# Embedding tower: the first eight interaction steps with two samples per matmul, the last layer 1 in two column tiles

## Chip, core and metric

The kernel runs on one core of one Trainium2 chip. The metric is the device time of one execution in microseconds; before the change it is 114.37 us, the median of 3 runs (113.25 to 114.45).

## The reference

512 samples, each with 26 embedding rows of 128 numbers, gathered from 26 tables by id, and one dense row. All 27 rows of a sample are multiplied with each other, the 351 products above the diagonal and the dense row go through three layers.

```python
e = jnp.stack([tbl_0[ids[:, 0]], ..., tbl_25[ids[:, 25]]], axis=1)
combined = jnp.concatenate([e, r_dense_x[:, None, :]], axis=1)      # 512 x 27 x 128
interact = jnp.einsum('bfd,bgd->bfg', combined, combined)
z = interact[:, _TRIU_I, _TRIU_J]                                    # 512 x 351
h = jnp.concatenate([z, r_dense_x], axis=1)                          # 512 x 479
h = jnp.maximum(h @ W_top1 + b_top1, 0.0)                            # 512
h = jnp.maximum(h @ W_top2 + b_top2, 0.0)                            # 256
y = h @ W_top3                                                       # 1
```

## The kernel before

**Embeddings.** `emb` holds 512 samples of 32 slots, 27 of them used, with the 128 numbers of a row on the partitions. Ten small tables (the "hot" ones) are not gathered: a one-hot mask made by VectorE (L290) is multiplied with a high and a low part of the table on TensorE (L427, L431), and ScalarE copies the result into `emb` (L359). This takes until about 54 us. The other 16 features are fetched by 64 gathers of GpSimd (L266), 128 rows each; TensorE transposes them (L442) and ScalarE copies them into `emb` (L364).

**Interaction.** The work on the gathered rows is cut into 18 steps: 0 to 14 have 4 gathers (32 samples), step 15 has 2, steps 16 and 17 one. In a step four samples are a group, and each sample is one matmul (L455) with its 32 slots as weights and its 27 as moving columns. The four samples of a group write the four partition quarters of one PSUM bank of `p_z`, so the array works in four column tiles of 32. Three banks are used in turn: step k waits for the merge of step k - 3. In the trace each float32 matmul of the program is two matmuls, each with its weight load, so a full step is 64. A merge on VectorE copies 14 of the 27 columns (L305) and lays the other 13 over them where the mask `second_sb` says so (L307), so that each product is kept once. When all samples of a block are merged, eight copies on VectorE and eight on ScalarE (L201) move them to `z`, laid out for layer 1.

**Layers.** There are six blocks of 128, 128, 128, 64, 32 and 32 samples. Layer 1 (L474) and layer 2 (L492) put 64 of the 128 output rows in each of two column tiles, in the last block 32 in each of four (`TILES`). Layer 3 is L500. Layer 1 of block n needs both halves of its copies to `z` and the two halves of the activation (L315, L372) of block n - 2.

**Order.** The order on TensorE, VectorE and ScalarE comes from `plan()`: a list of jobs with an engine, a time, what they need and an earliest time, from which the next job is taken greedily by start and then by the longest remaining chain. Where the plan sees TensorE idle for long enough, it puts in `fill` matmuls on blank data (L509). The plan also has a model of how many instructions TensorE can be given (`FETCH_RATE`, `FETCH_AHEAD`). GpSimd's gathers and SyncE's loads have an order of their own; `second_sb` and then the weights are loaded behind the last hot table.

Of the kernel before, what the change touches and what calls it, by code (L numbers as in the profile page):

```python
# [37 lines left out]
GROUP = 4  # L38

# [9 lines left out]
TILES = [2] * (BLOCKS - 1) + [4]  # L49
# [22 lines left out]
def step_groups(k):  # L72
    return range(STEP_AT[k] * SAMPLES // GROUP, STEP_AT[k + 1] * SAMPLES // GROUP)

GROUPS_MAX = max(len(step_groups(k)) for k in range(STEPS))

# [22 lines left out]
def tower(nc, table, gather_ids, hot_tables, hot_ids, x_t, x_rows, second, w1, w2, b2, w3, out):  # L100
    with ExitStack() as ctx:
# [28 lines left out]
        merged = sb("merged", [P, B // GROUP, MERGED], F32)  # L130
        second_sb = sb("second_sb", [P, GROUPS_MAX, HALF], I32)
# [54 lines left out]
        def step_columns(k, first, end):  # L186

            count = len(step_groups(k))
            return p_z[:, k % Z_RING, 0:count * SLOTS].rearrange("p (g c) -> p g c", g=count)[:, :, first:end]

        def step_merged(k, end):

            return merged[:, step_groups(k)[0]:step_groups(k).stop, 0:end]

        def copy_to_z(copy, n, s, signal):

            first, end = BLOCK_AT[n] // GROUP, BLOCK_AT[n + 1] // GROUP
            for j in range(4):
                dst = z[32 * j:32 * j + SLOTS, 0:columns(j), first * GROUP:end * GROUP]
                dst = dst.rearrange("p t (g s) -> p g t s", s=GROUP)  # L200
                last = copy(dst[:, :, :, s], merged[32 * s:32 * s + SLOTS, first:end, j * CQ:j * CQ + columns(j)])  # L201
            last.then_inc(signal, 1)
# [68 lines left out]
        def _(dve):  # L271
# [30 lines left out]
            def merge(k):  # L302

                dve.wait_ge(inter_done, k + 1)
                nc.vector.tensor_copy(step_merged(k, MERGED), step_columns(k, 0, MERGED)).then_inc(first_copied, 1)  # L305
                dve.wait_ge(first_copied, k + 1)
                nc.vector.copy_predicated(step_merged(k, HALF), second_sb[:, 0:len(step_groups(k))],  # L307
                                          step_columns(k, MERGED, SLOTS)).then_inc(second_merged, 1)
# [107 lines left out]
        def _(pe):  # L416
# [28 lines left out]
            def interact(k):  # L445
# [7 lines left out]
                for i, g in enumerate(step_groups(k)):  # L453
                    for s in range(GROUP):
                        last = nc.tensor.matmul(p_z[PAD * s:PAD * s + PAD, k % Z_RING, i * SLOTS:(i + 1) * SLOTS],  # L455
                                                emb[:, g * GROUP + s, :], emb[:, g * GROUP + s, 0:SLOTS],
                                                start=True, stop=True)
                last.then_inc(inter_done, 1)

            def layer1(n):  # L460
# [9 lines left out]
                rows = P // TILES[n]  # L470
# [7 lines left out]
            def layer2(n):  # L478
# [9 lines left out]
                rows = P // TILES[n]  # L488
# [48 lines left out]
LAYER1_TIME = {(128, 2): 3.5, (64, 2): 2.3, (32, 2): 2.3, (32, 4): 1.1}  # L537
# [8 lines left out]
def jobs():  # L546
# [20 lines left out]
    for k in range(STEPS):  # L567
# [3 lines left out]
        job(pe, 0.14 * n, [("t_copy", k), ("hot_copy", NH - 1), ("x_copy",), ("merge", k - Z_RING)], "interact", k, count=32 * n)  # L571
        job(dve, 0.22 + 0.1 * n, [("interact", k)], "merge", k)
    for n in range(BLOCKS):
# [4 lines left out]
        for s in HIGH_QUADRANTS:  # L578
            job(act, 0.76 + 0.007 * size, merges, "spread_act", n, s)
        job(pe, LAYER1_TIME[size, TILES[n]], [("spread", n, LOW_QUADRANTS[-1]), ("spread_act", n, HIGH_QUADRANTS[-1]),  # L580
            ("layer1_low", n - L_RING), ("layer1_high", n - L_RING), ("interact", STEPS - 1) if n == BLOCKS - 2 else ("hot_copy", NH - 1)], "layer1", n, count=64 * TILES[n])
        job(dve, 0.15 + 0.0042 * size, [("layer1", n), ("layer2", n - L_RING)], "layer1_low", n)
        job(act, 0.18 + 0.0034 * size, [("layer1", n), ("layer2", n - L_RING)], "layer1_high", n)
        job(pe, LAYER1_TIME[size, TILES[n]] / 2, [("layer1_low", n), ("layer1_high", n), ("layer3", n - 1) if n < BLOCKS - 1 else ("t_copy", STEPS - T_RING), ("y_out", y_of(n) - 1) if n < BLOCKS - 1 else None], "layer2", n, count=32 * TILES[n])
# [119 lines left out]
```

## Time and profile before

| | |
|---|---|
| median of 3 runs | 114.37 us (113.25 to 114.45) |
| the profiled execution | 113.93 us, span 112.1 us |
| TensorE matmuls | 98.6 us busy, 1980 matmuls |
| VectorE, ScalarE, GpSimd | 70.6, 61.8, 66.2 us busy |
| interaction matmuls L455 | 15.0 us busy, 1024 |
| layer 1 matmuls L474 | 16.8 us busy, 448 |

The span is the time between the first and the last instruction in the trace; the execution's own time has 1.8 us around it. A matmul's own duration (200 ns for L455) is from reading its operand to its end, and matmuls overlap, so the pace of a group is its length over its count. "issue" as the cause of idle time means that the engine waited for nothing that the profile shows.

### The profile page before, as it was taken

The page shows a single profiled execution, that of the slowest core. Times are in us where ns is not written, and L with a number is a line of the kernel's source. Part 1 is how long each engine was busy: PE and PEld are TensorE (multiplying, and loading weights), DVE is VectorE, ACT ScalarE, POOL GpSimd, SP SyncE. Part 2 cuts the span into 40 slices and gives each one's busy share as a digit, 9 for nine tenths or more (in the row PEclk, how much of TensorE's full clock was granted, in tenths as well). Part 3 has the DMA queues.
Part 4 walks back from the last instruction along what each step waited for, and adds up shares of the span by engine and source line. Part 5 has one row for each costly group of instructions (what it writes and reads, how often), then busy time and mean ns, then how long its engine had stood idle before and what let it go on. Part 6 is the DMA issues. An engine that isn't in the chain of part 4 may idle for free.

```text
span 112.1 us, 4542 instructions
## 1 busy us (share of the span) xinstructions
PE 98.6 (88%) x1980; PEld 79.3 (71%) x1980; DVE 70.6 (63%) x201; ACT 61.8 (55%) x130; POOL 66.2 (59%) x72
## 2 busy tenths in 40 slices
PE   5999699999999999969776659999999999897292
PEld 2446488888888878848555639998977978796280
DVE  5579999999999999970147718532184084681010
ACT  5067798674599966132505527733269179874022
POOL 3377777777777777786777677777777600000000
PEclk9999999999999999999999669999999999999965
DMA  2799976968878669893122112211222100000000
GB/s 69 230 274 398 322 249 202 319 202 194 333 232 270 244 175 183 200 359 92 47 75 54 47 53 66 63 53 47 64 59 53 53 26 6 0 6 6 0 6 1
DMA packets 6189, 14.94 MB, mean 133 GB/s; under 512 B 2021, under 2 KB 2021, under 8 KB 6027
## 3 DMA queue, kind: packets, MB, share of 16 engines
q1 hardware_dynamic: 3978, 10.20, 29.5%
q0 software_dynamic: 2048, 4.20, 12.9%
q8 instruction: 15, 0.25, 0.9%
q10 hardware_dynamic: 144, 0.26, 0.6%
q14 instruction: 4, 0.03, 0.1%
HBM read 14.65 MB, written 0.00 MB: 131 GB/s over the span
## 4 chain that ended last, share of the span: by engine, by line
PE 69%; DMA 12%; issue 9%; POOL 4%; DVE 3%; ACT 1%; ACTq 0%
PE p L474 15%; PE p_z L455 13%; PE p L431 12%; PE p L427 12%; DMA gathered<-in_table,row_ids 12%; PE p_t L442 8%; PE p L492 7%; POOL gathered L266 4%; DVE emb L273 2%; PE p L500 1%; PE p_t L492 1%; ACT emb L359 1%; PE p_t L500 0%; ACT h L383 0%; DVE blank L272 0%
## 5 line engine op out<-in xcount | busy, mean ns | idle before, releaser
L266 POOL DMA_INDIRECT gathered<-in_table,row_ids x64 | 65.3, 1021 | 22.2 <-issue 18.0
L427 PE MATMUL p<-mask,high 128*128 128x512 f32 x86 | 34.4, 400 | 0.0
L431 PE MATMUL p<-mask,low 128*128 128x512 f32 x86 | 33.8, 393 | 0.1
L290 DVE TENSOR_SCALAR mask<-hot_shifted 128x512 fp32r<-128x512 f32 x86 | 32.0, 432 | 1.9 <-ACT hot_shifted L344 1.9
L455 PE MATMUL p_z<-emb 128*32 128x27 f32 x1024 | 15.0, 200 | 5.2 <-issue 4.3
L201 ACT COPY z<-merged 27x128 f32<-27x128 f32 (+3 forms) x48 | 15.6, 324 | 6.2 <-DVE merged L307 5.6
L431 PEld LDWEIGHTS p<-mask,low 128*128 128x128 f32 x86 | 16.2, 188 | 3.9 <-DVE low L299 0.8
L474 PE MATMUL p<-z,w_sb 128*64 128x128 f32 (+3 forms) x448 | 16.8, 238 | 2.3 <-issue 2.1
L427 PEld LDWEIGHTS p<-mask,high 128*128 128x128 f32 x86 | 16.2, 188 | 3.2
L455 PEld LDWEIGHTS p_z<-emb 128*32 128x32 f32 x1024 | 12.4, 114 | 8.5 <-issue 6.4
L474 PEld LDWEIGHTS p<-z,w_sb 128*64 128x64 f32 (+1 forms) x448 | 15.7, 129 | 3.0 <-issue 2.5
L305 DVE COPY merged<-p_z 128x112 f32<-128x112 f32 (+2 forms) x18 | 4.7, 261 | 18.3 <-PE p_z L455 17.9
L359 ACT COPY emb<-p 128x512 f32<-128x512 f32 x10 | 11.3, 1127 | 9.0 <-PE p L431 9.0
L355 ACT CAST high<-tab 128x512 fp32r<-128x512 f32 (+1 forms) x20 | 12.2, 663 | 4.1 <-DMA tab<-in_hot_table 4.0
L299 DVE TENSOR_TENSOR low<-tab,high 128x512 fp32r<-128x512 f32 (+1 forms) x20 | 14.4, 718 | 0.0
L364 ACT COPY emb<-p_t 128x512 f32<-128x512 f32 (+2 forms) x18 | 9.7, 538 | 7.7 <-PE p_t L442 7.6
L442 PE MATMUL p_t<-identity,gathered 128*128 128x128 f32 x64 | 11.1, 293 | 1.8 <-DMA gathered<-in_table,row_ids 1.8
L201 DVE COPY z<-merged 27x128 f32<-27x128 f32 (+3 forms) x48 | 11.8, 245 | 0.9
L315 DVE TENSOR_SCALAR h<-p 64x512 f32<-64x512 f32 (+2 forms) x6 | 3.0, 505 | 13.2 <-PE p L474 12.9
L442 PEld LDWEIGHTS p_t<-identity,gathered 128*128 128x128 f32 x64 | 7.4, 145 | 4.7 <-issue 2.1
L344 ACT ACTIVATE hot_shifted<-hot_raw,chunk_row 128x512 f32<-128x512 int32 x10 | 7.3, 730 | 4.1 <-DMA hot_raw<-in_hot_ids 4.1
L492 PE MATMUL p<-h,w_sb 128*64 128x128 f32 (+2 forms) x160 | 8.8, 263 | 0.7 <-issue 0.7
(32 smaller groups left out, 43.1 us busy)
## 6 DMA issues: line engine op xcount, KB each, us to landing
tab<-in_hot_table SPq DMA_DIRECT2D x6, 512.0 KB, 5.3
hot_raw<-in_hot_ids SPq DMA_DIRECT2D x10, 256.0 KB, 5.3
tab<-in_hot_table SPq DMA_DIRECT2D x3, 640.0 KB, 4.2
gathered<-in_table,row_ids POOLq DMA_INDIRECT x64, 4.0
w_sb<-in_w SPq DMA_DIRECT2D x1, 1024.0 KB
w_sb<-in_w SPq DMA_DIRECT2D x1, 512.0 KB
tab<-in_hot_table ACTq DMA_DIRECT2D x1, 256.0 KB, 3.0
tab<-in_hot_table SPq DMA_DIRECT2D x1, 256.0 KB, 4.6
```

The source lines that it names most:

```text
L201: last = copy(dst[:, :, :, s], merged[32 * s:32 * s + SLOTS, first:end, j * CQ:j * CQ + columns(j)])
L266: nc.gpsimd.indirect_dma_start(gathered[:, g % G_RING, :], None, table, bass.IndirectOffsetOnAxis(row_ids[:, g:g + 1], 0)).then_inc(gather ...
L290: nc.vector.tensor_scalar(mask[:, m % MASK_RING, :], hot_shifted[:, e % TABLE_RING, :], float(-c), None, ALU.is_equal).then_inc(mask_ready, 1)
L299: nc.vector.tensor_tensor(low[:, slot, half(e, h)], tab[:, slot, half(e, h)], high[:, slot, half(e, h)], ALU.subtract).then_inc(low_ready, 1)
L355: nc.scalar.copy(high[:, e % TABLE_RING, half(e, h)], tab[:, e % TABLE_RING, half(e, h)]).then_inc(high_ready, 1)
L359: nc.scalar.copy(emb[:, :, NG + e], p_1[:, e % 2, :]).then_inc(hot_copied, 1)
L427: nc.tensor.matmul(p_1[:, e % 2, :], high[:, slot, c * D:(c + 1) * D], mask[:, m % MASK_RING, :], start=(c == 0), stop=False)
L431: last = nc.tensor.matmul(p_1[:, e % 2, :], low[:, slot, c * D:(c + 1) * D], mask[:, m % MASK_RING, :], start=False, stop=(c == HC[e] - 1))
L442: last = nc.tensor.transpose(p_t[:, k % T_RING, i * P:(i + 1) * P], gathered[:, g % G_RING, :], identity[:])
L455: last = nc.tensor.matmul(p_z[PAD * s:PAD * s + PAD, k % Z_RING, i * SLOTS:(i + 1) * SLOTS], emb[:, g * GROUP + s, :], emb[:, g * GROUP + ...
L474: last = nc.tensor.matmul(l1_columns(n, c, c + 1)[i:i + rows, 0], w1_sb[:, t, c * P + i:c * P + i + rows], z[:, t, BLOCK_AT[n]:BLOCK_AT[n ...
L492: last = nc.tensor.matmul(l2_columns(n, m)[i:i + rows], w2_sb[:, c, m * P + i:m * P + i + rows], h1[:, n % L_RING, c, 0:block_samples(n)], ...
```

## The change

The first eight steps (samples 0 to 255, the first two blocks) take two samples per matmul: the 64 slots of two neighbours as weights, their 2 x 27 slots as moving columns. The output has 64 rows and 54 columns, of which the two diagonal parts of 32 x 27 are used. Two such matmuls fill a bank's partitions, in two column tiles of 64. A step has half the matmuls; the merge copies both column halves, from `p_z` to the new `merged_pairs`, and the copies into `z` pick the diagonal parts. `second` is twice as large. Layer 1 of the last block is in two tiles, layer 2 of it stays in four. The plan gets other times and counts for the paired steps and for this layer, so the order moves too.

```diff
 GROUP = 4
+PAIR = 2
+PAIRED_STEPS = 8
...
-TILES = [2] * (BLOCKS - 1) + [4]
+TILES1 = [2] * BLOCKS
+TILES2 = [2] * (BLOCKS - 1) + [4]
...
 GROUPS_MAX = max(len(step_groups(k)) for k in range(STEPS))
+
+
+PAIRED_GROUPS = step_groups(PAIRED_STEPS).start
...
-        merged = sb("merged", [P, B // GROUP, MERGED], F32)
-        second_sb = sb("second_sb", [P, GROUPS_MAX, HALF], I32)
+        merged_pairs = sb("merged_pairs", [P, PAIRED_GROUPS, PAIR, MERGED], F32)
+        merged = sb("merged", [P, B // GROUP - PAIRED_GROUPS, MERGED], F32)
+        second_sb = sb("second_sb", [P, GROUPS_MAX, PAIR, HALF], I32)
...
         def step_columns(k, first, end):
 
             count = len(step_groups(k))
+            if k < PAIRED_STEPS:
+                both = p_z[:, k % Z_RING, 0:count * PAIR * SLOTS].rearrange("p (g s c) -> p g s c", g=count, s=PAIR)
+                return both[:, :, :, first:end]
             return p_z[:, k % Z_RING, 0:count * SLOTS].rearrange("p (g c) -> p g c", g=count)[:, :, first:end]
 
         def step_merged(k, end):
 
-            return merged[:, step_groups(k)[0]:step_groups(k).stop, 0:end]
+            if k < PAIRED_STEPS:
+                return merged_pairs[:, step_groups(k).start:step_groups(k).stop, :, 0:end]
+            return merged[:, step_groups(k).start - PAIRED_GROUPS:step_groups(k).stop - PAIRED_GROUPS, 0:end]
+
+        def step_second(k):
+
+            if k < PAIRED_STEPS:
+                return second_sb[:, 0:len(step_groups(k))]
+            return second_sb[:, 0:len(step_groups(k)), 0]
 
         def copy_to_z(copy, n, s, signal):
 
             first, end = BLOCK_AT[n] // GROUP, BLOCK_AT[n + 1] // GROUP
+            if end <= PAIRED_GROUPS:
+                source = merged_pairs[32 * s:32 * s + SLOTS, first:end, s % PAIR]
+            else:
+                source = merged[32 * s:32 * s + SLOTS, first - PAIRED_GROUPS:end - PAIRED_GROUPS]
             for j in range(4):
                 dst = z[32 * j:32 * j + SLOTS, 0:columns(j), first * GROUP:end * GROUP]
                 dst = dst.rearrange("p t (g s) -> p g t s", s=GROUP)
-                last = copy(dst[:, :, :, s], merged[32 * s:32 * s + SLOTS, first:end, j * CQ:j * CQ + columns(j)])
+                last = copy(dst[:, :, :, s], source[:, :, j * CQ:j * CQ + columns(j)])
...
                 dve.wait_ge(inter_done, k + 1)
                 nc.vector.tensor_copy(step_merged(k, MERGED), step_columns(k, 0, MERGED)).then_inc(first_copied, 1)
                 dve.wait_ge(first_copied, k + 1)
-                nc.vector.copy_predicated(step_merged(k, HALF), second_sb[:, 0:len(step_groups(k))],
+                nc.vector.copy_predicated(step_merged(k, HALF), step_second(k),
                                           step_columns(k, MERGED, SLOTS)).then_inc(second_merged, 1)
...
                 if k >= Z_RING:
                     pe.wait_ge(second_merged, k - Z_RING + 1)
                 pe.wait_ge(t_copied, k + 1)
-                for i, g in enumerate(step_groups(k)):
-                    for s in range(GROUP):
-                        last = nc.tensor.matmul(p_z[PAD * s:PAD * s + PAD, k % Z_RING, i * SLOTS:(i + 1) * SLOTS],
-                                                emb[:, g * GROUP + s, :], emb[:, g * GROUP + s, 0:SLOTS],
-                                                start=True, stop=True)
+                if k < PAIRED_STEPS:
+                    w = PAIR * SLOTS
+                    for i, g in enumerate(step_groups(k)):
+                        for half in range(2):
+                            first = g * GROUP + half * PAIR
+                            last = nc.tensor.matmul(p_z[64 * half:64 * half + 64, k % Z_RING, i * w:(i + 1) * w],
+                                                    emb[:, first:first + PAIR, :], emb[:, first:first + PAIR, 0:SLOTS],
+                                                    start=True, stop=True)
+                else:
+                    for i, g in enumerate(step_groups(k)):
+                        for s in range(GROUP):
+                            last = nc.tensor.matmul(p_z[PAD * s:PAD * s + PAD, k % Z_RING, i * SLOTS:(i + 1) * SLOTS],
+                                                    emb[:, g * GROUP + s, :], emb[:, g * GROUP + s, 0:SLOTS],
+                                                    start=True, stop=True)
                 last.then_inc(inter_done, 1)
...
-                rows = P // TILES[n]
+                rows = P // TILES1[n]
                 for c in range(C1):
                     for t in range(CQ):
                         for i in range(0, P, rows):
@@ -485,7 +516,7 @@
...
-                rows = P // TILES[n]
+                rows = P // TILES2[n]
...
@@ -568,8 +599,9 @@
         n = len(step_gathers(k))
         job(pe, 0.125 * n, [("t_copy", k - T_RING)], "transpose", k, at=landing(STEP_AT[k + 1]), count=2 * n)
         job(act, 0.17 + 0.11 * n, [("transpose", k)], "t_copy", k)
-        job(pe, 0.14 * n, [("t_copy", k), ("hot_copy", NH - 1), ("x_copy",), ("merge", k - Z_RING)], "interact", k, count=32 * n)
-        job(dve, 0.22 + 0.1 * n, [("interact", k)], "merge", k)
+        paired = k < PAIRED_STEPS
+        job(pe, (0.24 if paired else 0.14) * n, [("t_copy", k), ("hot_copy", NH - 1), ("x_copy",), ("merge", k - Z_RING)], "interact", k, count=(16 if paired else 32) * n)
+        job(dve, 0.22 + (0.145 if paired else 0.1) * n, [("interact", k)], "merge", k)
...
             if q >= MERGED:
-                second[:, p, :, q - MERGED] = 1
+                second[:, p, :, :, q - MERGED] = 1
```

TensorE's order, where the interaction begins. Before, behind the last hot matmul (`p_z<-emb` is the interaction, `p_t` the transposes, `p<-z,w_sb` layer 1; a program matmul is two in the trace):

```order
L455 MATMUL p_z<-emb 32x27 x224
L442 MATMUL p_t<-identity,gathered 128x128 x4
L455 MATMUL p_z<-emb 32x27 x32
L442 MATMUL p_t<-identity,gathered 128x128 x4
L455 MATMUL p_z<-emb 32x27 x32
L474 MATMUL p<-z,w_sb 64x128 x32
L442 MATMUL p_t<-identity,gathered 128x128 x4
L455 MATMUL p_z<-emb 32x27 x32
L474 MATMUL p<-z,w_sb 64x128 x32
```

Of the change:

```order
L480 MATMUL p_z<-emb 64x54 x112
L464 MATMUL p_t<-identity,gathered 128x128 x4
L480 MATMUL p_z<-emb 64x54 x16
L464 MATMUL p_t<-identity,gathered 128x128 x4
L486 MATMUL p_z<-emb 32x27 x64
L505 MATMUL p<-z,w_sb 64x128 x32
L464 MATMUL p_t<-identity,gathered 128x128 x4
L505 MATMUL p<-z,w_sb 64x128 x32
L464 MATMUL p_t<-identity,gathered 128x128 x4
```

The first eight steps, 224 + 32 matmuls, are 112 + 16. Step 9 comes ahead of the first layer 1 block, where it stood behind it.

TensorE's order around the third layer 1 block (`p<-h,w_sb` with 64 rows is layer 2, with one row layer 3). Before, from step 11:

```order
L455 MATMUL p_z<-emb 32x27 x32
L442 MATMUL p_t<-identity,gathered 128x128 x4
L500 MATMUL p<-h,w_sb 1x128 x2
L492 MATMUL p<-h,w_sb 64x128 x16
L455 MATMUL p_z<-emb 32x27 x32
L442 MATMUL p_t<-identity,gathered 128x128 x4
L474 MATMUL p<-z,w_sb 64x128 x32
L455 MATMUL p_z<-emb 32x27 x32
```

Of the change, from step 11:

```order
L486 MATMUL p_z<-emb 32x27 x32
L531 MATMUL p<-h,w_sb 1x128 x2
L523 MATMUL p<-h,w_sb 64x128 x16
L464 MATMUL p_t<-identity,gathered 128x128 x4
L540 MATMUL p_z<-blank 128x512 x5
L505 MATMUL p<-z,w_sb 64x128 x32
L464 MATMUL p_t<-identity,gathered 128x128 x4
L486 MATMUL p_z<-emb 32x27 x32
```

Step 12 and transpose group 13 stood ahead of layer 1 and now stand behind it; five filler matmuls come in.

TensorE's order at the end. Before, from step 16 on:

```order
L455 MATMUL p_z<-emb 32x27 x8
L500 MATMUL p<-h,w_sb 1x128 x2
L455 MATMUL p_z<-emb 32x27 x8
L474 MATMUL p<-z,w_sb 64x32 x32
L492 MATMUL p<-h,w_sb 64x64 x16
L474 MATMUL p<-z,w_sb 32x32 x64
L500 MATMUL p<-h,w_sb 1x64 x2
L492 MATMUL p<-h,w_sb 64x32 x16
L492 MATMUL p_t<-h,w_sb 32x32 x32
L500 MATMUL p<-h,w_sb 1x32 x2
```

Of the change:

```order
L486 MATMUL p_z<-emb 32x27 x48
L464 MATMUL p_t<-identity,gathered 128x128 x2
L531 MATMUL p<-h,w_sb 1x128 x2
L523 MATMUL p<-h,w_sb 64x64 x16
L486 MATMUL p_z<-emb 32x27 x16
L505 MATMUL p<-z,w_sb 64x32 x32
L531 MATMUL p<-h,w_sb 1x64 x2
L505 MATMUL p<-z,w_sb 64x32 x32
L523 MATMUL p<-h,w_sb 64x32 x16
L523 MATMUL p_t<-h,w_sb 32x32 x32
L531 MATMUL p<-h,w_sb 1x32 x2
```

Steps 14 and 15 and the last two transposes are together, and layer 2 of block 3 comes ahead of layer 1 of block 4. The last layer 1 has 32 matmuls of 64 rows for 64 of 32.

## Rows read from the trace of the kernel before

**Rows 1.** Page: busy us, share, instructions; DMA queue: packets, MB, share.

```profile
PE 98.6 (88%) x1980; PEld 79.3 (71%) x1980; DVE 70.6 (63%) x201; ACT 61.8 (55%) x130; POOL 66.2 (59%) x72
...
q8 instruction: 15, 0.25, 0.9%
```

**Rows 2.** PE timeline, first interaction steps: start, length, operation, [idle before <-cause].

```profile
54.70 3.52 PE L455 MATMUL p_z<-emb 128*32 128x27 f32 x236 [0.67 <-ACT emb L359]
58.97 1.84 PE L455 MATMUL p_z<-emb 128*32 128x27 f32 x127 [0.76 <-issue]
62.64 1.36 PE L455 MATMUL p_z<-emb 128*32 128x27 f32 x85 [1.83 <-issue]
63.92 1.12 PE L442 MATMUL p_t<-identity,gathered 128*128 128x128 f32 x4
64.97 0.75 PE L455 MATMUL p_z<-emb 128*32 128x27 f32 x38
66.94 0.44 PE L455 MATMUL p_z<-emb 128*32 128x27 f32 x26 [1.22 <-issue]
```

**Rows 3.** PE timeline, the last blocks.

```profile
97.62 0.31 PE L455 MATMUL p_z<-emb 128*32 128x27 f32 x11 [0.48 <-issue]
...
102.23 0.80 PE L492 MATMUL p<-h,w_sb 128*64 128x64 f32 x19 [0.73 <-issue]
102.96 1.13 PE L474 MATMUL p<-z,w_sb 128*32 128x32 f32 x108
106.16 0.35 PE L474 MATMUL p<-z,w_sb 128*32 128x32 f32 x18 [2.08 <-issue]
...
106.64 1.53 PE L492 MATMUL p<-h,w_sb 128*64 128x32 f32 x32
108.11 1.08 PE L492 MATMUL p_t<-h,w_sb 128*32 128x32 f32 x64
```

**Rows 4.** PE timeline, groups that run unbroken, by shape.

```profile
73.02 0.79 PE L455 MATMUL p_z<-emb 128*32 128x27 f32 x64
73.75 3.71 PE L474 MATMUL p<-z,w_sb 128*64 128x128 f32 x64
...
94.75 2.08 PE L474 MATMUL p<-z,w_sb 128*64 128x64 f32 x64
...
99.04 2.06 PE L474 MATMUL p<-z,w_sb 128*64 128x32 f32 x64
```

**Rows 5.** Groups by form: count, busy us, mean ns, idle before.

```profile
L305 DVE COPY merged<-p_z 128x112 f32<-128x112 f32 x15 | 4.1, 274 | 17.5 <-PE p_z L455 17.3
...
L509 PE MATMUL p_z<-blank 128*128 128x512 bf16 x12 | 2.8, 379 | 0.0
...
L305 DVE COPY merged<-p_z 128x28 f32<-128x28 f32 x2 | 0.4, 188 | 0.2
```

**Rows 6.** Tile second_sb: the merges that read it, durations ns min/median/max, first and last start.

```profile
L307 DVE COPY_PREDICATED merged<-second_sb,p_z x18: 189/282/292, 55.9 to 99.3; 128x104 f32<-128x104 int32 x15, 128x26 f32<-128x26 int32 x2, 128x52 f32<-128x52 int32 x1
```

**Rows 7.** PE timeline, around the third layer 1 block.

```profile
80.64 0.98 PE L455 MATMUL p_z<-emb 128*32 128x27 f32 x64
81.55 0.66 PE L442 MATMUL p_t<-identity,gathered 128*128 128x128 f32 x4
...
86.21 3.71 PE L474 MATMUL p<-z,w_sb 128*64 128x128 f32 x64
```

**Rows 8.** ScalarE timeline, copies into z: 128 samples, then 32.

```profile
82.85 3.26 ACT L201 COPY z<-merged 27x128 f32<-27x128 f32 x8
...
99.52 2.00 ACT L201 COPY z<-merged 27x32 f32<-27x32 f32 x8 [0.63 <-DVE merged L307]
```

**Rows 9.** Windows: length; busy of PE, PEld, DVE, ACT, POOL; granted clock; DMA.

```profile
62.60:69.00 6.40, 5.14 (x225) 4.34 (x226) 2.80 (x11) 2.21 (x5) 4.88 (x6) 0.73 0.22 58
106.20:112.10 5.90, 3.70 (x128) 3.03 (x128) 0.28 (x1) 1.58 (x7) 0.00 (x0) 0.58 0.01 3
```

**Rows 10.** GpSimd timeline: the last gather of table rows.

```profile
88.27 0.94 POOL L266 DMA_INDIRECT gathered<-in_table,row_ids  x1 [0.30 <-issue]
```

More of the change, by code:

```diff
@@ L536 @@
 FETCH_RATE, FETCH_AHEAD = 72.0, 350
-LAYER1_TIME = {(128, 2): 3.5, (64, 2): 2.3, (32, 2): 2.3, (32, 4): 1.1}
+LAYER_TIME = {(128, 2): 3.5, (64, 2): 2.3, (32, 2): 2.3, (32, 4): 1.1}
 def landing(gathers):
@@ L579, in jobs @@
             job(act, 0.76 + 0.007 * size, merges, "spread_act", n, s)
-        job(pe, LAYER1_TIME[size, TILES[n]], [("spread", n, LOW_QUADRANTS[-1]), ("spread_act", n, HIGH_QUADRANTS[-1]),
-            ("layer1_low", n - L_RING), ("layer1_high", n - L_RING), ("interact", STEPS - 1) if n == BLOCKS - 2 else ("hot_copy", NH - 1)], "layer1", n, count=64 * TILES[n])
+        job(pe, LAYER_TIME[size, TILES1[n]], [("spread", n, LOW_QUADRANTS[-1]), ("spread_act", n, HIGH_QUADRANTS[-1]),
+            ("layer1_low", n - L_RING), ("layer1_high", n - L_RING), ("interact", STEPS - 1) if n == BLOCKS - 2 else ("hot_copy", NH - 1)], "layer1", n, count=64 * TILES1[n])
         job(dve, 0.15 + 0.0042 * size, [("layer1", n), ("layer2", n - L_RING)], "layer1_low", n)
         job(act, 0.18 + 0.0034 * size, [("layer1", n), ("layer2", n - L_RING)], "layer1_high", n)
-        job(pe, LAYER1_TIME[size, TILES[n]] / 2, [("layer1_low", n), ("layer1_high", n), ("layer3", n - 1) if n < BLOCKS - 1 else ("t_copy", STEPS - T_RING), ("y_out", y_of(n) - 1) if n < BLOCKS - 1 else None], "layer2", n, count=32 * TILES[n])
+        job(pe, LAYER_TIME[size, TILES2[n]] / 2, [("layer1_low", n), ("layer1_high", n), ("layer3", n - 1) if n < BLOCKS - 1 else ("t_copy", STEPS - T_RING), ("y_out", y_of(n) - 1) if n < BLOCKS - 1 else None], "layer2", n, count=32 * TILES2[n])
         job(act, 0.36 + 0.0018 * size, [("layer2", n), ("layer3", n - L_RING)], "layer2_out", n)
@@ L662 @@
     x_rows = np.zeros((4, PAD, CQ, B), np.float32)
-    second = np.zeros((4, PAD, GROUPS_MAX, HALF), np.int32)
+    second = np.zeros((4, PAD, GROUPS_MAX, PAIR, HALF), np.int32)
     pair = {}
@@ L687 @@
         "x_rows": x_rows,
-        "second": second.reshape(P, GROUPS_MAX, HALF),
+        "second": second.reshape(P, GROUPS_MAX, PAIR, HALF),
         "w1": w1.reshape(P, CQ, H1),
```

## The prediction

> **What bounds the kernel now.** I read the page first: TensorE is busy for 98.6 of 112.1 us [rows 1], so what it does and why it stops decides. Then its timeline from 54.70 us, where the hot features are done and the interaction starts. The reader should look at the brackets [rows 2, 3]. Six times the engine stops with the cause "issue", that is, nothing in the profile holds it: no semaphore, no data. The stops are 0.76, 1.83, 1.22, 0.48, 0.73 and 2.08 us, 7.10 us together. Count the matmuls between them: from 58.97 it does 127 and stops, from 62.64 it does 85 + 4 + 38 = 127 and stops, from 102.23 it does 19 + 108 = 127 and stops. Each matmul has its weight load, so a stop comes after every block of about 254 instructions, and only when they are short. The page has one row of the "instruction" kind with 15 packets [rows 1], and 1980 matmuls / 127 is 15.6: one packet carries one such block. So TensorE runs out of instructions. The restarts show how fast blocks come when asked for back to back: 58.97 to 62.64 is 3.67 us, to 66.94 is 4.30; 97.62 to 102.23 is 4.61, to 106.16 is 3.93. The block that becomes usable at 58.97 was asked for 127 matmuls before, 109 after 54.70, and at the pace of that row (3.52 us for 236) this is 56.3: 2.7 us. I take 4.0 us per block, between the mean of the four, 4.13, and that of all five, 3.84, and keep 3.0 and 4.6 for the range.
>
> The gathers do not bind here: the last is issued at 88.27 [rows 10], and the work on its data comes after 97 us. VectorE and ScalarE have idle time all through the stretch.
>
> **The change, part by part.**
>
> *Paired steps, TensorE.* Eight steps of 32 calls become 16, so 64 matmuls become 32. Now the 512 take from 54.70 to 67.38, 12.68 us; without the three stops (3.81) and the transposes between (1.12) 7.75 us are left, 0.97 per step [rows 2]. The new form, 64 output rows by 54 columns, isn't in the trace. The nearest rows are layer 1 with the same two column tiles: 64 columns 2.08 us for 64, 32 columns 2.06, 128 columns 3.71 [rows 4], or 32.5, 32.2 and 58 ns each. Between 32 and 64 columns the time is flat, and 54 lies between; I take 32.3 ns, 1.03 us per step and 1.07 with the handover. The bounds are 0.78 us (54/128 of 58 ns, as if there were no flat part) and 1.86 us (58 ns). Eight steps: 8.56 us, **+0.8 us**.
>
> Against this stands a row: in four tiles 64 matmuls run in 0.79 us, 12 ns each [rows 4], far faster than in two. If a call is paid by its columns over the tiles that share the work, a pair has twice the columns and half the tiles, and a step takes twice 0.79, 1.6 us. I keep 1.07, since between 32 and 64 columns nothing is paid by the column; 1.6 is rival A.
>
> The Trainium skill's "TensorEngine Tiling (Array Packing)", section "Performance Considerations", has both readings. It gives column tiling a factor of 2 for a width of up to 64 and of 4 up to 32, which is rival A's rule and speaks against the change. It also says that a matmul of one column takes as long as one of about 60, with which the flat rows agree (32.2 and 32.5 ns).
>
> *The stops.* I count matmuls from 54.70; blocks end after 109, 236, 363 and every 127 on. In the new order, steps 0 to 6 and a transpose group of 4 make 228, so 236 falls 8 into step 7, at 54.70 + 7 x 1.07 + 0.6 + 0.26 = 63.05. Block 109 ends in step 3, near 58.4, 4.6 us before: no stop. Then come 24 more of step 7 (0.8), a transpose group (0.6), step 8 (0.8) and 35 of step 9 (0.45): 363 is reached 2.65 us after 236, and waits **1.35 us**. Layer 1 blocks at 3.71 us for 64 never outrun the loader. The next short block is 998 to 1125: 37 matmuls of layer 1 of block 3 (1.2), step 14 (0.8), 26 of step 15 (0.3), 2.3 us: a stop of **1.7 us**. The one after spans about 4.4 us, the next (layer 1 of block 5 in two tiles) about 4.05: none. So 7.10 us of stops become 3.05, **-4.05 us**.
>
> *Last layer 1.* 128 matmuls in four tiles take 1.13 + 0.35 us without the stop [rows 3]; 64 in two tiles with 32 columns take 2.06 [rows 4]: **+0.6 us**. The stop of 2.08 us that goes with it is counted above.
>
> *Merges.* Twice the columns: the copy goes from 274 ns at 112 columns and 188 at 28 [rows 5], 1.02 ns a column, to 0.39 us at 224; the predicated copy from 282 at 104 and 189 at 26 [rows 6] to 0.41 at 208. A merge goes from 0.59 to about 0.84 us, under the 1.07 us of a step, with three p_z buffers between: nothing on the path. The copies into z read another stride with as many elements. The mask load doubles to 104 KB, among the loads issued before the interaction begins; the first merge is at 55.9 us [rows 6]. Without this cover, 0.25 us a step, 2 us.
>
> *The order.* The planner moves step 12 and transpose 13 behind the third layer 1 block. After step 11 the chain to that block is the merge (0.59), ScalarE's eight copies (3.26, [rows 8]) and two handovers, 3.95 us. Now TensorE fills this with layer 3, layer 2 (32 at 58 ns, 1.86), step 12, and two transpose groups, and starts at 86.21 with nothing lost; step 11 began at 80.64 [rows 7]. In the new order it has layer 3, layer 2 and one transpose group, 3.0 us, then five filler matmuls (2.8 / 12 = 0.23 each, [rows 5]) of 1.15 us: 4.15 us, of which **1.15 are lost**. Layer 1 of block 3 comes 2.9 us after step 13, with a chain of a merge and about 2.4 us of copies (between 3.26 and 2.00, [rows 8]): 0.2 lost. Layer 1 of block 4 follows ScalarE's copy for transpose 17 (0.3) and 2.0 us of copies [rows 8], against 2.0 us of TensorE work: 0.4. With 0.1 for block 5, **+1.85 us** of waits that are not there now.
>
> *The clock.* The granted clock is 0.73 in the mean over 62.6 to 69.0 and 0.58 over the end [rows 9]: parts of both are at 1.2 and not 2.4 GHz, each time behind the longer stops. At the lower level four transposes take 1.12 us where they take 0.66 [rows 2, 7]; layer 2 of block 4 takes 1.53 and not 1.03, of block 5 1.08 and not 0.67 (by 10.5 ns each, from 108 in 1.13) [rows 3, 4]. With the longest stops gone I expect the full clock: **-1.35 us**.
>
> *Sum.* -4.05 + 0.8 + 0.6 + 1.85 - 1.35 = -2.15 us. The profiled execution took 113.93 us with a span of 112.1, so its like is 111.8. The median of the runs is 0.44 above it; between the two I forecast 112.0 us.
>
> **The rivals.**
>
> *A, the pair costs double* (slower). A step takes 1.6 us: 8 x 0.53 = 4.2 us more, of which the stop at 363 gives back 0.4. That is 115.8 us. It decides from 1.34 us per step, 42 ns a matmul, where the gain is gone. For it is the fall from 12 to 32 ns; against it the flat rows at the same tiles.
>
> *B, the clock still falls or the blocks come late.* Stops of 1.4 and 1.7 us and a filler stretch may be enough, and 1.35 us is lost again: 113.4. With blocks at 4.6 us the two stops grow by 1.2 together and two short ones of 0.75 together come: 113.95. The seen spread of 3.67 to 4.61 speaks for it.
>
> *C, more is won.* At 3.0 us per block the two stops shrink to 0.35 and 0.7: 110.0. Or the pair costs 0.8 us a step: 2.2 us less, 0.3 back: 110.1. The 2.7 us of the first block speaks for it.
>
> *D, nothing is won*, since the stops are not instruction supply. Then +0.8 + 0.6 + 1.85 are paid and the stops stay, the low clock too: 112.0 + 4.05 + 1.35 is 117.4. The three equal counts of 127 are against it.
>
> **How the numbers follow.** The forecast (110.8 to 113.2) has 0.50, C 0.18, B 0.21, A 0.09, D 0.02. A measurement of this kernel tells about 1% from no change, so "same" is 113.2 to 115.5. Faster: the forecast and C and a little of B, 0.71. Same: the rest of B, 0.18. Slower: A and D, 0.11. The range of 8 in 10 goes from C's bound, 110.0, to 114.4, past B, and leaves A and D out.
>
> **What would show it.** Right: a timeline with two "issue" stops of 1 to 2 us on TensorE, near 66 us and in step 15, 127 matmuls apart in count; 32 paired matmuls in about 1.05 us; the chain waiting for ScalarE's copies ahead of the third layer 1 block; full clock at the end. Wrong: paired steps over 1.3 us, stops that stay though the counts fall, merges that end later than the next step, or a granted clock as low at the end as before.

## The result, and the profile after

The changed kernel takes 109.31 us, the median of 4 runs (108.99 to 109.35); the kernel before 114.35 (113.25 to 114.45). The ratio is 0.959, with a 95% interval of 0.953 to 0.965: 4.1% faster. I had forecast 112.0 with a range of 110.0 to 114.4. The direction was right and the size was not: 5.0 us were won where I expected 2.4, and the time lies under the range. Some kernels have runs over 1.5% longer than their fastest, at a lower granted clock; the ratios leave these out, the medians and the ranges in brackets don't.

The page of the profiled execution (108.99 us, span 107.1), its part 1, TensorE's granted clock in 40 slices (9 is 90% or more of full speed), and the instruction packets:

```profile
PE 99.9 (93%) x1665; PEld 80.4 (75%) x1665; DVE 72.3 (68%) x201; ACT 62.7 (59%) x130; POOL 66.0 (62%) x72
...
PEclk9999999999999999999999999999999999999999
...
q8 instruction: 13, 0.21, 0.8%
```

315 matmuls fewer and two packets fewer than in [rows 1]. TensorE is busy for longer in a shorter span, and is at the upper clock level throughout, where [rows 9] had 0.73 and 0.58 in two stretches.

TensorE's timeline of the same execution, to be laid beside [rows 2, 3, 7] (start, length, operation, count, idle before):

```profile
54.82 6.74 PE L480 MATMUL p_z<-emb 128*64 128x54 f32 x224 [0.67 <-ACT emb L381]
61.49 0.66 PE L464 MATMUL p_t<-identity,gathered 128*128 128x128 f32 x4
62.08 1.14 PE L480 MATMUL p_z<-emb 128*64 128x54 f32 x32
63.15 0.66 PE L464 MATMUL p_t<-identity,gathered 128*128 128x128 f32 x4
63.74 1.88 PE L486 MATMUL p_z<-emb 128*32 128x27 f32 x128
65.58 3.71 PE L505 MATMUL p<-z,w_sb 128*64 128x128 f32 x64
...
79.96 0.66 PE L464 MATMUL p_t<-identity,gathered 128*128 128x128 f32 x4
80.45 1.24 PE L540 MATMUL p_z<-blank 128*128 128x512 bf16 x5
81.64 3.75 PE L505 MATMUL p<-z,w_sb 128*64 128x128 f32 x64
...
90.97 2.09 PE L505 MATMUL p<-z,w_sb 128*64 128x64 f32 x64 [0.38 <-issue]
92.98 0.95 PE L486 MATMUL p_z<-emb 128*32 128x27 f32 x82
95.01 0.32 PE L486 MATMUL p_z<-emb 128*32 128x27 f32 x14 [1.07 <-issue]
...
98.18 2.06 PE L505 MATMUL p<-z,w_sb 128*64 128x32 f32 x64 [0.49 <-ACT z L223]
100.17 0.38 PE L531 MATMUL p<-h,w_sb 128*1 128x64 f32 x4
100.74 2.06 PE L505 MATMUL p<-z,w_sb 128*64 128x32 f32 x64 [0.18 <-issue]
102.59 1.13 PE L523 MATMUL p<-h,w_sb 128*64 128x32 f32 x32
103.66 0.76 PE L523 MATMUL p_t<-h,w_sb 128*32 128x32 f32 x64
```

Three things are to be seen. The first eight steps and the two behind them run from 54.82 to 65.58 without a stop; the one that I had put into step 9 isn't there. One stop for instructions is left, 1.07 us at 95.01, in step 15, where I had put 1.7. The brackets of 0.38 and 0.18 also say "issue", but they aren't stops for instructions: ScalarE's copies, which these layer 1 blocks wait for, end just ahead of them:

```profile
78.33 3.21 ACT L223 COPY z<-merged 27x128 f32<-27x128 f32 x8 [0.85 <-DVE merged L329]
...
88.47 2.40 ACT L223 COPY z<-merged 27x64 f32<-27x64 f32 x8 [1.02 <-DVE merged L329]
...
98.65 1.99 ACT L223 COPY z<-merged 27x32 f32<-27x32 f32 x8
```

These are rows of ScalarE's timeline. They end at 81.54, 90.87 and 100.64; layer 1 starts at 81.64, 90.97 and 100.74. Ahead of the third layer 1 block the transposes end at 80.62 (79.96 + 0.66), and the filler lies in the 1.02 us from there to 81.64. So the waits for copies are 1.02, 0.38, 0.49 and 0.18, 2.1 us together.

The groups by form, with the new shapes (count, busy us, mean ns, idle before):

```profile
L480 PE MATMUL p_z<-emb 128*64 128x54 f32 x256 | 7.9, 223 | 0.7 <-ACT emb L381 0.7
...
L329 DVE COPY_PREDICATED merged_pairs<-second_sb,p_z 128x208 f32<-128x208 int32 x8 | 3.3, 413 | 0.3
L327 DVE COPY merged_pairs<-p_z 128x224 f32<-128x224 f32 x8 | 3.1, 388 | 6.2 <-PE p_z L480 5.9
```

The merges cost 0.39 and 0.41 us, as worked out, and TensorE never waits for one in this trace.

### The profile page after: what moved, and what is told of

Same layout as the page of the kernel before. It is cut to its first block, busy times and chain, and to the rows that moved or that the text cites. A ratio compares the mean times of both kernels' runs of the same rounds, so it can differ in the third digit from the quotient of the medians.

```text
span 107.1 us, 3912 instructions
## 1 busy us (share of the span) xinstructions
PE 99.9 (93%) x1665; PEld 80.4 (75%) x1665; DVE 72.3 (68%) x201; ACT 62.7 (59%) x130; POOL 66.0 (62%) x72
## 3 DMA queue, kind: packets, MB, share of 16 engines
q1 hardware_dynamic: 3978, 10.25, 29.4%
## 4 chain that ended last, share of the span: by engine, by line
PE 46%; POOL 27%; issue 11%; DMA 8%; ACT 4%; DVE 3%; ACTq 0%
POOL gathered L288 27%; PE p L505 16%; DMA gathered<-in_table,row_ids 8%; PE p_z L480 7%; PE p L523 6%; PE p_z L486 6%; PE p_t L464 5%; DVE emb L295 2%; ACT z L223 2%; PE p L453 1%; PE p L449 1%; PE p L531 1%; PE p_z L540 1%; ACT emb L381 1%; PE p_t L523 1%
## 5 line engine op out<-in xcount | busy, mean ns | idle before, releaser
L505 PE MATMUL p<-z,w_sb 128*64 128x128 f32 (+2 forms) x384 | 17.4, 248 | 1.1 <-issue 0.6
L505 PEld LDWEIGHTS p<-z,w_sb 128*64 128x64 f32 x384 | 16.4, 137 | 2.1 <-issue 1.5
L464 PE MATMUL p_t<-identity,gathered 128*128 128x128 f32 x64 | 10.2, 281 | 0.9 <-DMA gathered<-in_table,row_ids 0.9
L223 ACT COPY z<-merged 27x32 f32<-27x32 f32 (+3 forms) x32 | 9.2, 288 | 2.3 <-DVE merged L329 1.9
L223 ACT COPY z<-merged_pairs 27x128 f32<-27x128 f32 (+1 forms) x16 | 6.3, 394 | 5.5 <-DVE merged_pairs L329 5.3
L480 PE MATMUL p_z<-emb 128*64 128x54 f32 x256 | 7.9, 223 | 0.7 <-ACT emb L381 0.7
L480 PEld LDWEIGHTS p_z<-emb 128*64 128x64 f32 x256 | 7.6, 138 | 1.1 <-ACT emb L381 0.9
L523 PE MATMUL p<-h,w_sb 128*64 128x128 f32 (+2 forms) x160 | 8.2, 255 | 0.0
L394 ACT ACTIVATE h<-p 64x512 f32<-64x512 f32 (+2 forms) x6 | 2.7, 450 | 9.3 <-PE p L505 9.3
```

The costliest lines, as they stand in the source:

```text
L223: last = copy(dst[:, :, :, s], source[:, :, j * CQ:j * CQ + columns(j)])
L464: last = nc.tensor.transpose(p_t[:, k % T_RING, i * P:(i + 1) * P], gathered[:, g % G_RING, :], identity[:])
L480: last = nc.tensor.matmul(p_z[64 * half:64 * half + 64, k % Z_RING, i * w:(i + 1) * w], emb[:, first:first + PAIR, :], emb[:, first:first ...
L505: last = nc.tensor.matmul(l1_columns(n, c, c + 1)[i:i + rows, 0], w1_sb[:, t, c * P + i:c * P + i + rows], z[:, t, BLOCK_AT[n]:BLOCK_AT[n ...
L523: last = nc.tensor.matmul(l2_columns(n, m)[i:i + rows], w2_sb[:, c, m * P + i:m * P + i + rows], h1[:, n % L_RING, c, 0:block_samples(n)], ...
```

## The experiments

The theory, S: TensorE is supplied with instructions in blocks, one per 127 matmuls, at fixed counts, and what the change wins is the stops at these blocks. Against it: the stops are waits for something else, or they only move. After the first four runs a second question was open, why the stops shrank more than forecast. The four experiments from "The supply by itself" on were run twice each and are read mainly by their traces.

**Layer 1 back in four tiles, in the changed kernel.**

```diff
-                rows = P // TILES1[n]
+                rows = P // TILES2[n]
```

> The changed kernel in its own order, with layer 1 of the last block back in four column tiles (128 matmuls in the trace, not 64). Theory S (a stop comes when 127 matmuls pass faster than a block of instructions arrives, and the old stop of 2.08 us stood in this layer): the layer's own time falls by 0.6 us, but a stop of about 1.7 us comes back in it, so about 110.3 us, 1.0 above the changed kernel's 109.3. Rival N (that stop was owed to the three before it and is gone once the pairs have removed them): no stop in the layer, 108.7 us.

110.22 us (110.03 to 112.63, 4 runs), ratio to the kernel before 0.965 (0.954 to 0.976). Its TensorE timeline, in step 9 and at the end:

```profile
64.99 0.45 PE L486 MATMUL p_z<-emb 128*32 128x27 f32 x32 [0.35 <-issue]
...
100.63 1.04 PE L505 MATMUL p<-z,w_sb 128*32 128x32 f32 x99 [0.19 <-issue]
102.25 0.45 PE L505 MATMUL p<-z,w_sb 128*32 128x32 f32 x29 [0.58 <-issue]
...
104.38 0.19 PE L531 MATMUL p<-h,w_sb 128*1 128x32 f32 x1
105.97 0.25 PE L531 MATMUL p<-h,w_sb 128*1 128x32 f32 x3 [1.40 <-issue]
```

0.9 us slower by the medians (the intervals of the two ratios overlap), as S has it, but in two parts: 0.58 in the layer, and 1.40 at the next block, which now falls into layer 3. From 102.25 to 105.97 there are 29 + 32 + 64 + 1 = 126 matmuls. The more short matmuls ahead, the more stops. The first row is of interest later: up to there the program is the changed kernel's, and the stop that its trace doesn't have is here, 0.35 us long.

**Only the last layer 1 in two tiles, in the kernel before.**

```diff
-                rows = P // TILES[n]
+                rows = P // 2
```

> The kernel before in its own order, with layer 1 of the last block in two tiles and nothing else. Theory S: the stop of 2.08 us in that layer goes to under 0.3, the layer costs 0.6 more: about 112.8 us against 114.35. Rival N: the stop only moves behind the layer, 114.9 us.

111.73 us (110.99 to 112.53, 4 runs), ratio 0.977 (0.965 to 0.989). The timeline where [rows 3] had the stops of 0.73 and 2.08:

```profile
103.02 0.74 PE L492 MATMUL p<-h,w_sb 128*64 128x64 f32 x18 [0.45 <-issue]
...
103.62 2.03 PE L474 MATMUL p<-z,w_sb 128*64 128x32 f32 x63
...
105.90 1.12 PE L492 MATMUL p<-h,w_sb 128*64 128x32 f32 x32
106.96 0.76 PE L492 MATMUL p_t<-h,w_sb 128*32 128x32 f32 x64
```

The stop of 2.08 us is gone. It won 2.6 us by the ratio, with an interval of 1.3 to 4.0 that holds the 1.6 forecast. The trace shows a gain that the forecast left out: the clock stays up behind the layer, and layer 2 takes 1.12 and 0.76 us where [rows 3] has 1.53 and 1.08. Fewer instructions and a slower layer make a faster kernel.

**The changed kernel in the order of the kernel before.** The planner's costs are put back, the kernel's steps are not:

```diff
-        paired = k < PAIRED_STEPS
+        paired = False
...
-        job(pe, LAYER_TIME[size, TILES1[n]], [("spread", n, LOW_QUADRANTS[-1]), ("spread_act", n, HIGH_QUADRANTS[-1]),
+        job(pe, LAYER_TIME[size, TILES2[n]], [("spread", n, LOW_QUADRANTS[-1]), ("spread_act", n, HIGH_QUADRANTS[-1]),
```

(and the count of that job)

> The changed kernel with the order of the kernel before on all three engines. If the waits ahead of the layer 1 blocks 2, 3 and 4 are as costly as I put them (1.15 + 0.2 + 0.4 us), they go: about 107.5 us. If the time they take is lost elsewhere in the old order (a stop for instructions takes their place, since step 12 and its 64 matmuls then come sooner), 109.0 to 109.5 us.

107.51 us (107.32 to 107.67, 4 runs), ratio 0.942 (0.934 to 0.950), 1.8 us under the changed kernel. **And the kernel before in the order of the changed one:**

```diff
-        job(pe, 0.14 * n, [("t_copy", k), ("hot_copy", NH - 1), ("x_copy",), ("merge", k - Z_RING)], "interact", k, count=32 * n)
-        job(dve, 0.22 + 0.1 * n, [("interact", k)], "merge", k)
+        paired = k < 8
+        job(pe, (0.24 if paired else 0.14) * n, [("t_copy", k), ("hot_copy", NH - 1), ("x_copy",), ("merge", k - Z_RING)], "interact", k, count=(16 if paired else 32) * n)
+        job(dve, 0.22 + (0.145 if paired else 0.1) * n, [("interact", k)], "merge", k)
```

(and the last layer 1 with the cost and count of two tiles)

> The kernel before with the order of the changed kernel on all three engines, its steps and tiles as before. Order costs here what it costs there, 1.7 to 2.1 us: 116.3 us. If stops for instructions hide the waits, 114.5 us.

116.13 us (114.66 to 120.81, 12 runs), ratio 1.019 (1.011 to 1.026), 2.1 us. The order costs 1.8 us in the one kernel and 2.1 in the other, near my 1.85 us, but what it costs isn't the waits for copies alone. In the kernel before the new order puts steps 8 and 9 together, 128 short matmuls, and a new stop for instructions comes into them (its trace is of the longest of the 12 runs):

```profile
72.35 0.65 PE L455 MATMUL p_z<-emb 128*32 128x27 f32 x32 [1.09 <-issue]
```

In the changed kernel the old order gives TensorE step 12 to do while ScalarE copies, and it then waits for something new. Its timeline:

```profile
79.85 0.76 PE L486 MATMUL p_z<-emb 128*32 128x27 f32 x64
81.86 0.66 PE L464 MATMUL p_t<-identity,gathered 128*128 128x128 f32 x4 [1.26 <-DMA gathered<-in_table,row_ids]
...
98.05 0.74 PE L523 MATMUL p<-h,w_sb 128*64 128x64 f32 x18 [0.73 <-issue]
```

The 2.1 us of waits for copies are gone and 1.26 us for a gather have come; two more waits for gathers, 0.76 and 0.54 us, lie ahead of the interaction. From the first interaction matmul to the last of the kernel the two traces differ by 1.15 us (50.22 and 49.07); another 0.52 us of the 1.7 between these two executions lie ahead of it (54.82 and 54.30). Those aren't the order's: with the changed kernel's own order the interaction begins at 54.42 and 54.30 in two other traces (layer 1 in four tiles, and no filler). In this order the gathers are the next bound.

**Filler away**, in the changed kernel and its order:

```diff
-                if what == "fill":
+                if what == "fill" and i[0] == 0:
```

> The changed kernel in its own order without the five filler matmuls ahead of the third layer 1 block. I put the wait there at 0.95 us and the filler's end 0.2 us behind it. Filler hidden in the wait: 109.1 us, the same as with it. If the filler is what holds the block: 108.1 us. If the clock falls without it: 110 us or more.

108.82 us (108.41 to 109.57, 4 runs), ratio 0.954 (0.943 to 0.966): between two of the three answers, and its interval holds the changed kernel's ratio. The timeline has the wait bare, 1.05 us, with the clock at 1.0; ahead of it, as in the run with layer 1 in four tiles, step 9 has a stop:

```profile
64.88 0.45 PE L486 MATMUL p_z<-emb 128*32 128x27 f32 x32 [0.37 <-issue]
...
79.59 0.66 PE L464 MATMUL p_t<-identity,gathered 128*128 128x128 f32 x4
81.29 3.72 PE L505 MATMUL p<-z,w_sb 128*64 128x128 f32 x64 [1.05 <-issue]
```

From the start of the transposes to the start of layer 1 it is 1.70 us here and 1.68 with the filler. So the filler is hidden, and the wait is what costs.

**Block boundaries moved by 36 matmuls**, in the changed kernel with the old order: the warm-up does the same columns in four times as many instructions.

```diff
-            for i in range(WARM):
-                nc.tensor.matmul(p_2[:], blank[:, 0:P], blank[:], start=True, stop=True)
+            for i in range(4 * WARM):
+                nc.tensor.matmul(p_2[:, 0:128], blank[:, 0:P], blank[:, 0:128], start=True, stop=True)
```

> The changed kernel in the order of the kernel before, with the 12 warm-up matmuls of 512 columns cut into 48 of 128: the same columns, 72 more instructions ahead of everything. It moves each block boundary by 36 matmuls and nothing else. Supply in blocks at fixed counts: the stop near 97 us (0.95 us in the run without the shift) now falls into a stretch of longer matmuls and goes; 106.8 us against 107.5. If boundaries don't sit at fixed counts, or the stop covers a wait that shows once it is gone: 107.5 us, no change.

106.04 us (105.50 to 106.22, 6 runs), ratio 0.933 (0.928 to 0.939), 1.5 us under the run without the shift by the medians and 1.0 by the ratios, whose intervals overlap; 0.7 was expected. Blocks do sit at fixed counts: 72 instructions at 1 to 6 us of the span decide on a stop 90 us later. No stop for instructions is left in its trace. Its two waits for gathers within the interaction, and in the last two rows the place where the other had 0.73 us:

```profile
77.10 0.66 PE L464 MATMUL p_t<-identity,gathered 128*128 128x128 f32 x4 [0.50 <-DMA gathered<-in_table,row_ids]
...
91.05 0.33 PE L464 MATMUL p_t<-identity,gathered 128*128 128x128 f32 x1 [0.75 <-DMA gathered<-in_table,row_ids]
...
96.69 1.16 PE L523 MATMUL p<-h,w_sb 128*64 128x64 f32 x32
97.64 2.04 PE L505 MATMUL p<-z,w_sb 128*64 128x32 f32 x64
```

The waits for gathers within the interaction are as long as without the shift, 0.50 + 0.75 against 1.26 us. What the trace is shorter by beyond the stop lies ahead of the interaction, which begins at 53.93 and not at 54.30; that this comes from the shift isn't shown. So what the shift is shown to be worth is the stop, about 0.7 us. This is the fastest version of the study, 3% under the changed kernel.

**Twelve paired steps and not eight**, old order, no shift (`PAIRED_STEPS = 12`).

> The changed kernel in the order of the kernel before, with 12 paired steps instead of 8. A paired step costs TensorE 0.93 us against 0.80, and blocks 9 to 12 lie among layer matmuls, where no stop is left to remove: 4 x 0.13 = 0.5 us slower than with 8, 108.0 us. If pairs win wherever they are (0.25 us a step, as in the first eight), 106.5 us.

107.25 us (106.77 to 107.56, 4 runs), ratio 0.944 (0.937 to 0.952), against 0.942 with eight: the same. I had expected 0.5 us more. The trace has no wait for a gather within the interaction, where the run with eight waits 1.26 us, so the time that the pairs cost has probably gone into that wait.

**The supply by itself.** Every matmul of the first eight steps of the kernel before twice:

```diff
-                for i, g in enumerate(step_groups(k)):
+                for i, g in list(enumerate(step_groups(k))) * (2 if k < 8 else 1):
```

> The kernel before with every matmul of the first eight steps done twice into the same place (1024 in the trace instead of 512, in four column tiles). Both theories of instruction supply: the run goes at the loader's pace, 127 matmuls per 4.1 us, so the 512 more cost 16.5 us: about 131 us, with a stop every 127. Rival D (the stops are not supply): the 512 more cost 512 x 12 ns = 6.1 us and bring no new stops: 120.6 us. The spread of the restarts shows how even the loader is.

129.31 us, ratio 1.139 (1.122 to 1.156). 512 more matmuls cost about 15 us (128.81 against 113.93 in the two profiled executions) and not the 6.1 of their own pace. Its TensorE timeline:

```profile
59.12 1.74 PE L455 MATMUL p_z<-emb 128*32 128x27 f32 x128 [1.12 <-issue]
62.85 2.09 PE L455 MATMUL p_z<-emb 128*32 128x27 f32 x127 [1.99 <-issue]
66.40 2.15 PE L455 MATMUL p_z<-emb 128*32 128x27 f32 x128 [1.46 <-issue]
70.77 2.13 PE L455 MATMUL p_z<-emb 128*32 128x27 f32 x127 [2.23 <-issue]
74.32 2.03 PE L455 MATMUL p_z<-emb 128*32 128x27 f32 x128 [1.42 <-issue]
77.88 0.53 PE L455 MATMUL p_z<-emb 128*32 128x27 f32 x21 [1.52 <-issue]
```

127 or 128 matmuls, then a stop, again and again. The restarts are 3.73, 3.55, 4.37, 3.55 and 3.56 us apart, 3.75 in the mean. **And the pairs of the changed kernel three times:**

```diff
+                            for _ in range(3):
```

(around the paired matmul)

> The changed kernel with every paired matmul of the first eight steps done three times into the same place (768 program matmuls in steps 0 to 7 become a run of paired work that nothing else interrupts). A block of 127 then takes 127 x 29.3 ns = 3.72 us. Theory P (the prediction's: the next block is asked for when the engine passes the boundary and is usable 4.0 us later): every block in the run ends with a stop of about 0.3 us, some 8 of them, and the kernel takes 109.3 + 512 x 2 x 29.3 ns / 2 = 124.3 us, plus 2.4: 126.7 us. Theory H (the block is asked for earlier, when the queue ahead of the engine reaches the boundary, and only after a stop is that head start lost): no stop in the run, 124.3 us.

123.45 and 125.36 us; the profiled one is the first, and has the eight steps but the last in one row:

```profile
54.75 19.97 PE L481 MATMUL p_z<-emb 128*64 128x54 f32 x672 [0.67 <-ACT emb L381]
```

672 matmuls without a stop, over five blocks' worth, at (19.97 - 0.22) / 671 = 29.4 ns, 3.74 us per block. This refutes 4.0 us per block where the engine doesn't stop. It doesn't yet show a head start, as blocks that were waited for came after 3.55 us too. To see whether a block needs less than the 3.55 us that it never fell under in that run, **24 fast matmuls were put ahead of each step's 96 paired ones, then 48:**

```diff
+                    for i, g in list(enumerate(step_groups(k)))[:3]:
+                        for s in range(GROUP):
+                            nc.tensor.matmul(p_z[PAD * s:PAD * s + PAD, k % Z_RING, i * SLOTS:(i + 1) * SLOTS],
+                                             emb[:, g * GROUP + s, :], emb[:, g * GROUP + s, 0:SLOTS],
+                                             start=True, stop=True)
```

(with `[:3] * 2` for the 48)

> As the run with the pairs thrice, and each of the first eight steps begins with 24 matmuls (of the trace) in four column tiles, which are overwritten. A block of 127 now holds 25 of them (9.4 ns each) and 102 paired ones (29.2 ns): 3.2 us. That is less than every spacing that the engine had when it waited block after block (3.55 to 4.37 us), so the theory without a head start gives a stop of 0.3 us or more at each of the 7 blocks in the run, 0.5 in the mean, and 124.4 + 1.8 + 3.5 = 129.7 us. With a head start, the time of the 64 instructions ahead of a boundary, 0.6 to 0.9 us, 3.2 us is enough: no stop or one or two short ones, 126.2 us.

127.73 us, no stop in the eight steps. But the mix cost more than planned, 3.42 us for 120, so that most blocks took 3.5 to 3.8 us and the run tells little.

> As the run before this one, with 48 fast matmuls ahead of each step's 96 paired ones and not 24: the pair and fast groups took 3.42 us for 120 there, so 144 take about 3.65 us and a block of 127 takes 3.2 us, 9 blocks in the run. Without a head start a block is usable 3.55 us or more after the one before (the least seen when the engine waited for each): a stop at every block, 0.3 to 0.9 us, 127.7 + 1.8 + 9 x 0.5 = 134 us. With a head start of 0.6 to 0.9 us that holds as long as no stop has come: at most one or two stops, 129.5 us. If a first stop takes the head start away, all blocks behind it in the run show stops too, up to 133 us.

133.77 us. By its time alone this is the answer "no head start" (134), and it would be wrong to read it so. The timeline:

```profile
70.30 0.59 PE L479 MATMUL p_z<-emb 128*32 128x27 f32 x44
71.32 0.25 PE L479 MATMUL p_z<-emb 128*32 128x27 f32 x4 [0.43 <-issue]
...
78.45 0.31 PE L479 MATMUL p_z<-emb 128*32 128x27 f32 x11
79.04 0.53 PE L479 MATMUL p_z<-emb 128*32 128x27 f32 x37 [0.28 <-issue]
```

There are three stops up to step 9, of 0.43, 0.28 and 0.60 us, 1.3 us and not 4.5; the rest of the time is in the mix, whose groups took 3.8 us for 144 where I planned 3.65, and in the tail. Up to the first stop the boundaries are crossed at 57.52, 60.80, 64.07, 67.61 and 71.32: the first two blocks came 3.28 and 3.27 us after the boundary before, with no stop at all. Of the blocks that the engine waited for behind a stop none came under 3.55; one in this run, at 82.50, came 3.46 us behind one with hardly a wait.

```
the engine had stopped at the boundary before (23): 3.97 us in the mean, 3.55 to 4.61
it had crossed it without a stop (25):              3.53 us in the mean, 1.86 to 5.22; 14 under 3.55
```

To see what makes the difference, I took the 141 boundaries of eleven traces (the changed kernel, the one before and nine experiments; from each trace's third boundary on), each 256 recorded TensorE instructions after the last, with the time at which the first instruction behind it started, and asked how long after it the next packet starts:

```
boundary crossed after a stop (33):  1.47 us in the mean, 1.03 to 2.04
boundary crossed without one (108):  0.60 us in the mean, -0.38 to 2.26
spread (standard deviation) of the delay, counted from
  the boundary itself                 0.63 us
  32 instructions ahead of it         0.46 us
  64 instructions ahead of it         0.34 us
  96 instructions ahead of it         0.47 us
(from 1.3 us behind the end of the packet before where that is later, three delays over 3 us left out)
```

The delay is most even when it is counted from where the engine is some 64 instructions short of the boundary; at 48 it is as even, 0.34, and at 80 nearly, 0.38, so this isn't a sharp number. The Trainium skill, "TensorE: Matmul & The Clock Gate", "Architectural detail: the array is 16× 32×32, not 1× 128×128", gives TensorE a queue of 64 instructions. It would be full when a block runs out unhindered, and empty after a stop. The counts agree with that number, but no run here changed the depth, so the head start is measured and its mechanism is argued. Nor does it explain all: three of the 25 blocks above came 4.68, 4.96 and 5.22 us after a boundary crossed without a stop, their packets having started 2.0 to 2.3 us after it.

## Why the prediction was wrong

- **What bounds the kernel** was right. The stops are supply in blocks of 127 matmuls at fixed counts: the run with everything twice, the shift, the layer alone, and the 48 stops that each end 1.2 to 1.6 us behind a packet show it.
- **The size of the stops** is the step that failed. "A stop of 1.35 us at 363" was 0, "a stop of 1.7" was 1.07; 7.10 us became 1.07 and not 3.05. The period of 4.0 us is right for blocks behind a stop (3.97 in the mean of 23), but I used it for blocks behind a boundary crossed without one. There the next block is asked for about 0.9 us sooner (1.47 against 0.60). In the changed kernel the boundary after 236 matmuls was crossed at 62.24 and that after 363 at 65.13, 2.89 us later and without a stop. It was close: in two more traces of the same program up to there (layer 1 in four tiles, and no filler) the block came after 3.14 and 3.16 us, with stops of 0.35 and 0.37. The stop in step 15 was 0.74 and 0.48 us in these two, so that the two stops together are 1.07, 1.09 and 0.85 us, against 3.05. The kernel before had shown it: my 2.7 us for the first block, the only one of my five behind an unhindered boundary, is 3.0 in the trace (the boundary was crossed at 55.98), and I averaged it away. The stops of the kernel before fed on themselves: each took away the head start of the next. Removing the first was worth more than its own length. Worth 2.0 us, most of the miss.
- **A pair at 32.3 ns** was mis-sized: it is (6.74 - 0.22) / 223 = 29.2 ns. I had divided a group's length by its count; the length has one matmul's own 0.22 us in it, and the same sum on the row of 64 columns gives (2.08 - 0.22) / 63 = 29.5. A step costs 0.93 and not 1.07 us with the handover, the eight 7.8 us from 54.82 to 63.22 without the transposes, against 7.75 before. "+0.8" was +0.05. The flat rows were the right ones to read. Rival A is refuted: 0.93 us per step and not 1.6. The factors of 2 and 4 for column tiling in the Trainium skill, "TensorEngine Tiling (Array Packing)", "Performance Considerations", aren't borne out as a price for this shape: a step in two tiles takes 0.93 us and one in four tiles that runs unbroken 0.79 [rows 4], 1.2 times and not twice. The pair isn't faster in itself; that the eight steps took 7.75 us before, 0.97 each, is in part the low clock behind the stops [rows 9].
- **Last layer 1** was right, 2.06 us and no stop in it; alone it is worth 2.6 us (1.3 to 4.0) in the kernel before and 0.9 in the changed one. That the two parts overlap is likely, but not beyond the noise.
- **Merges** were right, 0.39 and 0.41 us, hidden.
- **The order**: the waits for copies are 2.1 us where I had 1.85, and the old order on the new kernel is 1.8 us faster. That the two numbers are so near is in part luck, since the old order swaps these waits for 1.26 us of waiting for a gather, and part of the 1.8 lies ahead of the interaction.
- **The clock** was right: layer 2 takes 1.13 and 0.76 us (1.03 and 0.67 forecast, low by the same division), at the upper level throughout.
- **Sum with the measured terms**: -6.03 (stops) + 0.05 + 0.6 + 2.0 (waits, less 0.1 that was there) - 1.2 (clock) = -4.6 us, against 4.9 between the two profiled executions. The other 0.3 us I haven't traced.
- **The range** was too narrow on the low side. Rival C had 3.0 us per block (110.0) or cheap pairs (110.1), each alone. Both came in part (stops of 1.07 us for its 1.05, pairs at 0.93 us a step for its 0.8), and together they would give 108.1.

## What to carry to other kernels

Where an engine stops with the cause "issue" and the counts of instructions between the stops are equal, suspect that it runs out of instructions; the test is whether the stops end a fixed time behind an instruction packet, here 1.2 to 1.6 us. Then fewer instructions that each take longer win, here even where the layer by itself got 0.6 us slower. Such stops hold each other up, so price their removal from a block that comes behind an unhindered boundary and not from the spacing of blocks behind stops. A planner's order is worth a run by itself: the new costs gave back up to 1.8 us, and the old order with the new kernel and a shift of the boundaries was the fastest at 106.0 us.

## What I hadn't expected of the hardware

72 instructions added in the first microseconds took a stop of 0.73 us off the kernel, 90 us later, because they moved the boundaries. And the kernel before spreads more from run to run (112.8 to 117.6 us over 13 runs, 112.8 to 114.4 without the seven longest) than the changed one (108.99 to 109.35 over 4) or the shifted one (105.50 to 106.22 over 6). A single stop differs too: the one in step 15 measured 1.07, 0.74 and 0.48 us in the changed kernel and its two close relatives. That the stops make the spread isn't shown.
